# Attention over an image: chunk 0 in three passes, raw q tiles in SBUF, one bound for q, k and v

**Profiler page.** One profiled execution on the slowest core, in us unless ns is written; L12 is line 12 of the kernel. 1 busy time (PEld: TensorE's weight loads), 2 busy tenths in 40 slices (PEclk: granted clock), 3 DMA queues, 4 the chain that ended last, 5 costly groups with the idle time before them and its releaser, 6 DMA issues.

```text
span 434.3 us, 10474 instructions; the slowest of 8 cores (432.5 to 434.3 us)
## 1 busy us (share of the span) xinstructions
PE 410.5 (95%) x3324; PEld 268.6 (62%) x3324; DVE 368.6 (85%) x626; ACT 317.0 (73%) x608; POOL 64.9 (15%) x66
## 2 busy tenths in 40 slices
PE   3778898999999999999999999999999999999995
PEld 1444355665666666666666666666666666666664
DVE  4986786998888999899988998899889998976655
ACT  4738657787887677776877687767777777778893
POOL 5555664112310000000100010001000000000000
PEclk9896999999999999999999999999999999999999
DMA  7700100000000020001100020001000200011201
GB/s 189 240 3 9 37 2 2 2 0 2 2 2 2 0 62 15 2 2 37 38 2 2 20 57 0 2 20 57 2 2 0 76 2 2 2 38 39 72 2 38
DMA packets 9314, 11.75 MB, mean 27 GB/s; under 512 B 3340, under 2 KB 4334, under 8 KB 9262
## 3 DMA queue, kind: packets, MB, share of 16 engines
q1 hardware_dynamic: 9074, 10.89, 9.1%
q10 hardware_dynamic: 188, 0.19, 0.2%
HBM read 7.81 MB, written 3.15 MB: 25 GB/s over the span
## 4 chain that ended last, share of the span: by engine, by line
PE 82%; DVE 8%; issue 4%; DMA 2%; ACT 1%; SPq 1%; DVEq 0%; ACTq 0%
PE acc_bank L615 28%; PE s_bank L590 12%; PE s_bank L578 12%; PE m_bank L496 12%; PE s_bank L579 12%; DVE part_max L906 4%; DVE x_part_max L928 2%; DMA x_stage<-x_parts 2%; PE y_bank L663 1%; PE y_bank L665 1%; PE y_bank L664 1%; PE y_bank L651 1%; DVE p_lo L1025 1%; DVE x_lo L952 1%; DMA k_hi<-max_rows 0%
## 5 line engine op out<-in xcount | busy, mean ns | idle before, releaser
L815 ACT ACTIVATE p_hi<-s_bank 128x512 f16<-128x512 f32 x255 | 151.5, 594 | 87.3 <-PE s_bank L590 87.0
L1025 DVE TENSOR_TENSOR p_lo<-s_bank,p_hi 128x512 f16<-128x512 f32 x247 | 169.3, 685 | 36.8 <-ACT s_bank L823 35.4
L906 DVE TENSOR_REDUCE part_max<-m_bank 128x1 f32<-128x512 f32 x256 | 172.9, 680 | 13.6 <-PE m_bank L496 12.7
L823 ACT ACTIVATE s_bank<-s_bank 128x512 f32<-128x512 f32 x247 | 147.4, 597 | 0.0
L615 PE MATMUL acc_bank<-v_ops,p_hi 128*128 128x193 f16 x1024 | 145.7, 246 | 0.0
L615 PE MATMUL acc_bank<-v_ops,p_lo 128*128 128x97 f16 x1024 | 139.9, 207 | 0.2 <-DVE p_lo L1025 0.2
L615 PEld LDWEIGHTS acc_bank<-v_ops,p_lo 128*128 128x128 f16 x1024 | 98.8, 97 | 16.1 <-issue 4.8
L615 PEld LDWEIGHTS acc_bank<-v_ops,p_hi 128*128 128x128 f16 x1024 | 100.0, 98 | 13.0 <-issue 0.7
L496 PE MATMUL m_bank<-q_hi,k_hi 96*128 96x512 f16 x256 | 97.9, 385 | 5.3 <-DVE part_max L906 2.8
L590 PE MATMUL s_bank<-k_hi,q_hi 98*128 98x512 f16 x255 | 97.0, 380 | 1.3 <-DMA k_hi<-max_rows 1.3
L578 PE MATMUL s_bank<-k_lo,q_hi 96*128 96x512 f16 x255 | 96.7, 379 | 0.0
(11 more groups left out here) (161 smaller groups left out, 270.2 us busy)
## 6 DMA issues: line engine op xcount, KB each, us to landing
x_stage<-x_parts SPq DMA_DIRECT2D x16, 256.0 KB, 7.4
y_sb<-x SPq DMA_DIRECT2D x8, 384.0 KB, 3.6
y<-y_sb SPq DMA_DIRECT2D x14, 192.0 KB, 2.1
y<-y_sb SPq DMA_DIRECT2D x4, 96.0 KB, 1.9
k_hi<-max_rows SPq DMA_DIRECT2D x18, 1.0 KB, 2.0
w_in<-w_parts ACTq DMA_DIRECT2D x1, 144.0 KB, 3.0
w_in<-w_parts SPq DMA_DIRECT2D x1, 144.0 KB, 3.1
k_hi<-k_hi SPq DMA_DIRECT2D x1, 96.0 KB, 2.1
```

Source lines behind the costliest of these rows:

```text
L815: nc.scalar.activation(p_hi[:, g % P_RING, :], s, ACT.Exp, bias=P_SHIFT, scale=exp_scale)
L823: nc.scalar.activation(full, s, ACT.Exp, bias=P_SHIFT, scale=exp_scale).then_inc(p_done, 1)
L906: nc.vector.tensor_reduce(part_max[:, kt, qb:qb + 1], m_bank[number % M_RING][:, :], axis=AX.X, op=ALU.max).then_inc(max_taken, 1)
L1025: nc.vector.tensor_tensor(p_lo[:, g % P_RING, :], s_bank[g % S_RING][:, :], p_hi[:, g % P_RING, :], ALU.subtract).then_inc(p_lo_done, 1)
```

**Starting point.**

- time, median of 3 (lowest to highest): 436.26 us (436.15 to 436.42)
- profiled execution: its time, and the span of its slowest core: 435.96 us, 434.3 us
- spans of the 8 cores: 432.5 to 434.3 us
- busy TensorE / VectorE / ScalarE / GpSimd: 410.5 / 368.6 / 317.0 / 64.9 us
- chain of work that ended last, by engine: TensorE 82%, VectorE 8%, issue 4%, DMA 2%
- granted TensorE clock, 20 to 30, 30 to 35, 35 to 40, 40 to 45 us: 0.90, 0.73, 0.59, 1.00
- TensorE busy in the same stretches: 8.37 of 10, 2.55 of 5, 5.00 of 5, 4.38 of 5 us

**Task.**

```python
t = einsum('bchw,oc->bohw', x, Wt) + bt          # (8, 288, 64, 64)
Q, V, K = t[:, :96], t[:, 96:192], t[:, 192:]    # each (8, 96, N)
score = einsum('bcq,bck->bqk', Q, K) / sqrt(96)
index = softmax(score, axis=1)                   # over q
out = einsum('bcq,bqk->bck', V, index)
y = einsum('bchw,oc->bohw', out, Wd) + bd + x
```

**Patch.** Chunk 0 now takes three passes over q, of 8, 12 and 12 tiles, with the sums of the first two corrected by factors. The tiles q2 to q7 are copied unscaled to SBUF (into the part of x's staging buffer that is free by then) as soon as they are made, and are split from there once the scale is known; before, they waited in PSUM banks, and q4 to q7 were made between the first maxima. One bound serves q, k and v in place of three; ScalarE takes the scale from a register; the two constant rows of q come from a small buffer by DMA instead of a GpSimd memset. The order of the tiles, of the maxima in chunk 0, of GpSimd's work and of VectorE's start is new. The diff, cut to its core:

```diff
-    FIRST_QB = 2
-    PASSES = [(0, 0, KT * FIRST_QB), (0, KT * FIRST_QB, QT)] + [(c, 0, QT) for c in range(1, CHUNKS)]
+    FIRST_QBS = (0, 2, 5, CHUNKS)
+    FIRST = len(FIRST_QBS) - 1
+    PASSES = [(0, KT * a, KT * b) for a, b in zip(FIRST_QBS, FIRST_QBS[1:])] + [(c, 0, QT) for c in range(1, CHUNKS)]
...
+    Y_AT = {(0, 2): ("v", 2), (0, 6): ("v", 3),
+            (1, 1): ("v", 4), (1, 4): ("v", 5), (1, 7): ("k", 2), (1, 10): ("v", 6),
+            (2, 1): ("v", 7), (2, 9): ("k", 3),
+            (3, 2): ("k", 4), (3, 7): ("k", 5), (3, 12): ("k", 6), (3, 17): ("k", 7)}
+    FACTOR_AT = (2, 3)
+    WD_AT = (2, 6)
+    RAW_HI_AT = {(0, 1): 5, (0, 3): 6, (0, 5): 7}
+    RAW_COPY_AT = {(1, 0): 5, (1, 2): 6, (1, 5): 7}
...
-    for i in range(KT - 1):
-        due = BASE[2] - BASE[1] - EARLY_MAXES
-        MAX_AT[0][2 * i] = [(1, EARLY_MAXES + n) for n in range(i * due // (KT - 1), (i + 1) * due // (KT - 1))]
-    pairs = (BASE[2] - BASE[1]) // 2 - AHEAD
-    for i in range(pairs):
-        MAX_AT[1][2 * i] = [(2, n) for n in range(i * MAXES // pairs, (i + 1) * MAXES // pairs)]
+    early = [(p, n) for p in range(1, FIRST) for n in range(BASE[p + 1] - BASE[p])] + [(FIRST, n) for n in range(MAXES)]
+    early = early[EARLY_MAXES:]
+    early_pairs = [(p, r) for p in range(FIRST) for r in range(0, BASE[p + 1] - BASE[p], 2)][:-AHEAD]
+    for i, (p, r) in enumerate(early_pairs):
+        MAX_AT[p][r] = early[i * len(early) // len(early_pairs):(i + 1) * len(early) // len(early_pairs)]
...
     (sync)
+                if j == 4:
+                    sp.wait_ge(row_const_set, 1)
+                    rows = q_hi[L:LS, :].rearrange("r (j n) -> r j n", n=CHUNK)
+                    sp.dma_start(rows, row_const[:, :].unsqueeze(1).broadcast_to([2, CHUNKS, CHUNK]))\
+                        .then_inc(q_rows_in, 16)
...
     (gpsimd)
             for j in range(CHUNKS):
                 pool.wait_ge(x_hi_done, 2 * j + 1)
+                if j >= 1:
+                    pool.wait_ge(xb_lo_done, min(j + 1, CHUNKS - 2))
...
-            nc.gpsimd.memset(q_hi[L:LS, :], 2.0 ** ROW_LOG).then_inc(columns_set, 1)
...
+            copied_v_lo(0)
+            for i in range(2, 5):
+                copy_lo("q", i)
+            copied_v_lo(1)
+            for g in range(4):
+                pool_lo(g)
+            copied_v_lo(2)
+            for g in range(4, 8):
+                pool_lo(g)
+            copied_v_lo(3)
+            copy_lo("k", 1)
+            first_parts(0)
...
     (tensor)
+            make_tile("k", 0)
+            make_tile("q", 0)
             make_tile("v", 0)
-            make_tile("k", 0)
-            make_tile("v", 1)
-            make_tile("q", 0)
-            make_tile("v", 2)
-            make_tile("v", 3)
             make_tile("q", 1)
-            make_tile("v", 4)
-            make_tile("v", 5)
-            make_tile("q", 2)
-            make_tile("v", 6)
+            for i in range(1, CHUNKS - 2):
+                make_tile("v", i)
+                make_tile("q", i + 1)
             turn_stats()
-            make_tile("q", 3)
             spread_stats()
-            make_tile("v", 7)
+            make_tile("v", CHUNKS - 2)
+            make_tile("q", CHUNKS - 1)
+            make_tile("v", CHUNKS - 1)
             max_product(0, 0)
             max_product(0, 1)
             turn_v(0)
-            max_product(0, 2)
-            make_tile("q", 4)
...
     (scalar)
+            def raw_to_sbuf(i):
+                act.wait_ge(raw_made, i - FIRST_RAW + 1)
+                act.wait_ge(xa_lo_done, i - FIRST_RAW + 1)
+                act.wait_ge(x_max_done, i - FIRST_RAW + 1)
+                nc.scalar.activation(raw_q(i), tile_bank("q", i)[0:L, :], ACT.Copy).then_inc(raw_out, 1)
+
+            def raw_hi(i):
+                act.wait_ge(raw_out, i - FIRST_RAW + 1)
+                nc.scalar.activation(q_hi[0:L, cols(i)], raw_q(i), ACT.Copy, scale=half_scale)\
+                    .then_inc(tile_hi_done, 1)
...
                 if j >= 2:
                     v_to_sbuf(j - 2)
-            for i in range(CHUNKS - 2, CHUNKS):
-                v_to_sbuf(i)
+                if j - 1 >= FIRST_RAW:
+                    raw_to_sbuf(j - 1)
+            v_to_sbuf(CHUNKS - 2)
+            raw_to_sbuf(CHUNKS - 1)
             act.wait_ge(scale_step, HALVES_KNOWN)
+            nc.scalar.reg_load(half_scale, to_half[0:1, 0:1].bitcast(I32))
             tile_hi("k", 0)
             tile_hi("q", 0)
+            v_to_sbuf(CHUNKS - 1)
             tile_hi("q", 1)
-            tile_hi("q", 2)
+            raw_hi(2)
             turned_v_hi(0)
...
     (vector)
-            for j in range(CHUNKS - 1):
-                if j == 0:
-                    dve.wait_ge(x_ones_set, 1)
+            dve.wait_ge(x_ones_set, 1)
+            for j in range(CHUNKS - 2):
                 xb_lo(j)
                 x_maximum(j)
-                if j == 1:
+                if j == 0:
                     weight_bounds()
-            x_maximum(CHUNKS - 1)
+            for j in range(CHUNKS - 2, CHUNKS):
+                x_maximum(j)
             x_all_maximum()
-            xb_lo(CHUNKS - 1)
+            for j in range(CHUNKS - 2, CHUNKS):
+                xb_lo(j)
             find_scales()
+            for n in range(4):
+                take_max(0, n)
             held_lo("k", 0)
-            take_max(0, 0)
-            take_max(0, 1)
-            held_lo("q", 0)
-            for n in range(2, KT * FIRST_QB):
+            for n in range(4, KT * FIRST_QBS[1]):
                 take_max(0, n)
             join_max(0)
             split_max(0)
+            held_lo("q", 0)
             held_lo("q", 1)
             for n in range(EARLY_MAXES):
                 take_max(1, n)
```

More of the change, by code:

```diff
@@ L74, in attention_conv_kernel @@
     PASS_OF = [p for p, (_, first, end) in enumerate(PASSES) for _ in range(first, end)]
-    QK = [(name[0], int(name[1:])) for name in "k0 q0 q1 q2 q3 q4 q5 q6 q7 k1 k2 k3 k4 k5 k6 k7".split()]
+    QK = [(name[0], int(name[1:])) for name in "k0 q0 q1 q2 q3 q4 k1 q5 q6 q7 k2 k3 k4 k5 k6 k7".split()]
     FROM_PSUM = 3
+    FIRST_RAW = 2
+    RAWS = CHUNKS - FIRST_RAW
+    TILES_MADE = [(name[0], int(name[1:])) for name in "k0 q0 q1 k1 k2 k3 k4 k5 k6 k7".split()]
     TILE_BANK = {"k0": "s0", "q0": "s1", "q1": "s2", "q2": "a0", "q3": "a1", "q4": "a0", "q5": "a1", "q6": "a0",
                  "q7": "a1"}
[L82 to L89, removed]
+    Y_USES = [(name[0], int(name[1:])) for name in "v0 v1 k1 v2 v3 v4 v5 k2 v6 v7 f0 k3 k4 k5 k6 k7".split()]
+    Y_AT = {(0, 2): ("v", 2), (0, 6): ("v", 3),
[3 rows of a table added]
+    FACTOR_AT = (2, 3)
+    WD_AT = (2, 6)
+    RAW_HI_AT = {(0, 1): 5, (0, 3): 6, (0, 5): 7}
+    RAW_COPY_AT = {(1, 0): 5, (1, 2): 6, (1, 5): 7}
     EARLY_MAXES = 4
@@ L106, in attention_conv_kernel @@
             MAX_AT[at[0]][at[1]] = [(p + 2, 2 * i), (p + 2, 2 * i + 1)]
-    JOIN_AT = [BASE[1] - 1] + [BASE[p + 1] - BASE[p] - 2 * AHEAD - 1 for p in range(1, LAST_PASS)]
+    JOIN_AT = [BASE[p + 1] - BASE[p] - 2 * AHEAD - 1 for p in range(LAST_PASS)]
     def maxima_at(p, r):
         due = MAX_AT[p].get(r - r % 2, ())
-        if p == 0:
-            return (due[0:1], due[1:2], due[4:5]) if r % 2 == 0 else (due[2:3], due[3:4], due[5:])
-        return due[r % 2:r % 2 + 1], (), due[2:] if r % 2 else ()
+        return due[r % 2:r % 2 + 1], due[2 + r % 2:3] if r % 2 == 0 else due[3:]
     POOL_LO = list(range(BASE[1]))
-    POOL_BEHIND = {("k", 2): [0], ("k", 3): [1, 2], ("k", 4): [3, 4], ("v", 2): [5, 6]}
     TURN_AT = [QT - 8] * LAST_PASS + [6]
@@ L155, in attention_conv_kernel @@
         stat_max = sb("stat_max", [P, 1])
[L156 to L160, removed]
+        stat_diag = sb("stat_diag", [P, 3])
+        stat_all = sb("stat_all", [P, 3])
+        bound = sb("bound", [P, 1])
+        inverse_bound = sb("inverse_bound", [P, 1])
+        to_half = sb("to_half", [P, 1])
+        v_to_half = sb("v_to_half", [P, 1])
         v_power = sb("v_power", [P, 1])
@@ L221, in attention_conv_kernel @@
         tile_made = sem("tile_made")
+        raw_made = sem("raw_made")
+        raw_out = sem("raw_out")
         tile_hi_done = sem("tile_hi_done")
@@ L275, in attention_conv_kernel @@
         HALVES_KNOWN = 7
-        S_SCALE_KNOWN = 8
-        V_POWER_KNOWN = 9
+        V_HALVES_KNOWN = 8
+        S_SCALE_KNOWN = 9
+        V_POWER_KNOWN = 10
         def half_cols(a):
@@ L293, in max_cols, with raw_q @@
         def max_cols(p):
-            return cols(0 if p <= 1 else p)
+            return cols(0 if p < FIRST else p)
+        def raw_q(i):
+            return x_stage[0:L, i - FIRST_RAW, 0, :]
         def tile_bank(kind, i):
@@ L427, in pool_lo @@
                                         ALU.subtract).then_inc(pool_lo_done, 1)
[L429 to L454, removed]
@@ L455, in _, with first_parts @@
-            copied_v_lo(CHUNKS - 1)
+            def first_parts(p):
+                for half in range(2):
```

(126 more changed lines are left out.)

171 lines of the change are left out of this document (85 added, 86 removed).

**Predicted.** TensorE was taken as the bound after about 70 us, so only the stretch before could move: 3.5 us from the earlier row plus 1 us of wait, 4.5 us off 436.26 us, gave 431.8 us, range 428.0 to 436.0.

**Effect.** New time over old: 1.0146, so slower.

The changed kernel takes 442.54 us (median of 4, 441.95 to 443.1) against 436.2 us: a ratio of 1.0146, 95% interval 1.0131 to 1.0161. It is 6.3 us slower. The profiled execution took 441.95 us, with spans of 438.6 to 440.4 us on the eight cores. One execution of a later variant, the changed kernel with two passes, was slow on one die only (503.15 us, granted clock 0.82 to 0.87 on its cores) and is left out of that variant's time.

A forecast was written before the change was run, and what follows sets the result against it.

The forecast's parts named there:

- a wait of 1 us that goes: Chunk 0, ahead of the second pass: the wait for the maxima, about 1 us, was to go.
- the early row: Start of the kernel: the rows of the first maxima, sent at 44.26 us before, were to leave about 3.5 us earlier.
- the removal of q4 to q7 from between the first maxima: Between the first maxima: q tiles made earlier, so 6.2 us with one split of 0.75 us ahead, 2.5 us less.
- I keep: Whole kernel: 3.5 + 1 = 4.5 us of the 436.26 us were to be kept, giving 431.8 us.
- The stretch after 70 us has TensorE as its bound: After about 70 us: TensorE busy 39.39 of 40 us between 80 and 120 us, VectorE close behind at 37.12.
- The scales come 1 us earlier: Ahead of the scales: 1.5 us back from the diagonal, perhaps 1 us from VectorE, less about 1.5 us; net 1 us.
- The term for the diagonal: Ahead of the scales: VectorE's diagonal took 1.69 us beside GpSimd's memset; with that gone, 1.5 us back.
- The first eight maxima take 6.2 us, and their row leaves 3.5 us earlier: First product to eighth maximum: 6.2 us instead of 8.7, 2.5 us less; the row about 3.5 us earlier.
- VectorE's denser passes cost 3.9 us a pair of tiles: Chunk 0, passes 1 and 2: 3.7 maxima and 3.9 us a pair of tiles, against 3.2 and 3.5 us before.
- The strongest way to the other side: 14 tiles ahead of the scales at lower clock: scales 3 us later, denser passes 3 us more, 438 us; slower 0.15.
- a cheaper first pass: Chunk 0, pass 0: fewer maxima in return for the denser passes 1 and 2; no size given.

**Why the prediction was wrong.**

The forecast was 431.8 us, 4.5 us faster; the kernel took 442.54 us, 6.3 us slower than 436.2 us. The 4.5 us were a row of maxima that leaves 3.5 us earlier and a wait of 1 us that goes, all of it kept to the end. Counted at the tiles of the slowest cores, the first scores came 1.4 us later, chunk 0 took 2.4 us longer (63.9 us from tile 0 to 32, 61.5 before) and chunk 1 another 2.4 us. What failed is the early row; the removal of q4 to q7 from between the first maxima, counted as pure gain; "I keep", as the lead into the second pass was mostly work put off; and the k tiles, which the sum left out.

**The main cause is TensorE's clock: 2.7 to 3.0 of the 6.3 us.** Before, the matmuls of the tiles q4 to q7 ran between the first column maxima, and filled the time in which TensorE waits for VectorE to reduce each product (0.68 us a reduction). The change makes those tiles ahead of the scales. The prediction counted only the time they took there. Between the first maxima TensorE is then busy 3.15 of 5 us (35 to 40 us), and the granted clock falls to the lower level (1.2 GHz) from about 41 to 54 us: 0.50 in that stretch, where it was 1.00 before, with 28 matmuls in 13.2 us instead of 44. With 26 dummy matmuls of 384 columns put in that place, and nothing else but a wait for ScalarE's raw copies, the clock stays at 1.00, the ninth tile of scores comes at 63.0 us instead of 66.1, and the kernel takes 439.52 us. That is 3.0 us less between the times and 2.7 us by the ratios to the kernel before (1.0146 and 1.0083). The waits ahead of the fall are short; in the changed kernel from 35 to 41.2 us, and the first product behind it:

```profile
PE m_bank L528 <- ACT q_hi L802: 1.1, 1, 1.1
PE m_bank L528 <- DVE part_max L958: 0.8, 3, 0.3
...
41.27 1.19 PE L528 MATMUL m_bank<-q_hi,k_hi 96*128 96x512 f16 x2 [0.87 <-DVE part_max L958]
```

(total us, times, longest us). Four waits of 1.9 us in all stand ahead, and the clock fell in the fifth, of 0.87 us. The Trainium skill, in "TensorE: Matmul & The Clock Gate", section "HAM oscillation — how this bites in real kernels", tells of the clock falling where matmuls wait for a DMA; the trace agrees on the effect, with waits on VectorE and ScalarE in the place of the DMA. The Trainium skill, in the same page's section "Loop structure matters more than you think", says that a VectorE copy out of PSUM does not cool TensorE between dense groups of matmuls; here the groups are single products, and the trace shows the clock at 0.50.

**The second cause is where the tiles of k are made.** The prediction left them out. Before, k2 to k4 were made in the first pass of chunk 0, where TensorE had room (busy 3.90 and 4.22 of 5 us from 45 to 55 us); after, k4 and k5 fall into chunk 1, where TensorE is busy all the time (38.00 of 38 us from 109 to 147 us), and each puts off the next tile of scores by about 1.2 us. One of them in the changed kernel:

```profile
115.81 0.38 PE L626 MATMUL s_bank<-k_hi,q_hi 98*128 98x512 f16 x1
...
116.06 0.59 PE L549 MATMUL y_bank<-x_hi,wa_hi 128*96 128x512 f32 x1
...
117.19 0.40 PE L563 MATMUL y_bank<-x_lo,wa_hi 128*96 128x512 f32 x1
117.43 0.39 PE L613 MATMUL s_bank<-k_lo,q_hi 96*128 96x512 f16 x1
```

With the dummies and the k tiles where they had been, the kernel takes 437.63 us, a ratio to before of 1.0028 against 1.0083 with the dummies alone: 0.55%, 2.4 us, or 1.9 us between the times (chunk 1 wins 2.4 us and chunk 0 gives 0.5 us back). Making only k4 and k5 earlier, without the dummies, brought 441.52 us, which cannot be told from the changed kernel.

**What is left** of the loss is 0.28%, 1.2 us (1.0 us between the two times), and its cause was not shown by a run. The timelines place it ahead of the scores: in that last kernel tile 0 comes 2.0 us later than before the change (49.8 against 47.7 us on the slowest cores), while chunk 0 and chunk 1 take as long as before (61.4 and 35.4 us; 61.5 and 35.4).

Point by point:

- *The stretch after 70 us has TensorE as its bound.* Right for chunk 1 and later, where TensorE is busy without a break and the tiles come at the same pace in both kernels but for the k tiles. In the last two passes of chunk 0 VectorE appears to set the pace: from 66 to 109 us it is busy 39.12 of 43 us in the changed kernel, a pair of tiles takes what VectorE's own work on it was counted at (3.9 us), and TensorE's waits there are all for VectorE's reductions:

```profile
PE m_bank L528 <- DVE part_max L958: 2.7, 6, 1.0
```

- *The scales come 1 us earlier.* The term for the diagonal was right: with GpSimd's memset gone it took 0.23 us instead of 1.69. But the scales came at 32.0 us, 0.2 us earlier. TensorE could not transpose the maxima before the 14 tiles ahead of it, the last of which waited 1.63 us for VectorE's x_lo of the two late chunks; these two took 2.36 us beside GpSimd's own, where others took 0.68 us each.
- *The first eight maxima take 6.2 us, and their row leaves 3.5 us earlier.* This step failed by 4.5 us: the row left 1.0 us later. The length was nearly right: 36.77 to 43.26 us, 6.5 us. The start was not: the first product came 2.7 us later than before. Two things stood ahead of it. ScalarE copied raw q7 ahead of the first split; with the split put ahead of that copy the first product came at 35.5 us, and the kernel took 441.53 us, at most a small part of the loss. It could not come sooner, as TensorE makes v6, q7 and v7 ahead of it, to 35.7 us, where before the change it made only v7 there, to 32 us. Part of that ran at half the clock, 0.50 from 31 to 34 us on the slowest core. Three cores of the same execution kept 1.00 from 30 to 35 us; their tile 0 came at 47.8 to 48.4 us, on the other five at 48.4 to 49.1. No run took this stretch away; it is there in the kernel with the dummies too (0.67 from 30 to 35 us).
- *VectorE's denser passes cost 3.9 us a pair of tiles, and the gain ahead of them is kept.* The cost was right: tiles 8 to 32 took 47.0 us, 3.9 us a pair (before 40.0 us, 3.3 a pair, where the forecast had counted 3.5). "I keep" failed: a lead of 3.2 us at tile 8 turned into 3.8 us behind at tile 32, as VectorE entered the second pass with about 27 maxima done instead of 32. By the forecast's own prices the twelve pairs were 4.8 us dearer, which it set against a cheaper first pass without a price; they were 7.0 us dearer, and the first pass 4.5 us cheaper (17.0 us from tile 0 to 8, 21.5 before). With the dummies the lead at tile 8 was 6.2 us, and it was lost as well: 1.0 us behind at tile 32. So the lead was for the most part work put off. The wait ahead of the second pass did go (1.35 us for the row of maxima before), but TensorE now waited 2.04 us for VectorE just before it.
- *The strongest way to the other side: ScalarE's raw copies make the 14 tiles run at the lower clock.* The clock was named, but in the wrong place. Those tiles ran at full clock from about 13.6 us (matmuls of 0.39 us, 0.63 us up to then); it fell twice behind them, from about 31 to 34 us and between the maxima from about 41 to 54 us.

The third pass, the largest part of the change, is no cause of the loss. With dummies and the k tiles back, three passes took 437.63 us and two passes 440.77 us, 3.1 us more. On the cores that kept the full clock in both, the pass itself is worth about 1.6 us; the rest is a fall of the clock with two passes.

**To carry to other kernels.**

Before work is moved away from TensorE's waits, look at what the waiting engine is left with: here single matmuls between reductions, with waits of 0.2 to 1.1 us, ended with the clock at 0.50, and what came behind ran at half speed for 13 us, until after a stretch in which TensorE was busy all the time (5.00 of 5 us from 50 to 55 us). Read the granted clock and the count of matmuls beside the busy share, and put work that has to be done anyway (here tiles of q and k) into such stretches, rather than where TensorE has no slack. A schedule that opens a pass earlier by putting off reductions has only borrowed the time, if the engine that reduces is the one that sets the pace of the next pass. Read the clock on every core: the cores of one execution differed here, and those that kept the full clock show what the rest of a change is worth.

**What the runs showed of the hardware.**

VectorE's smallest operations became long beside GpSimd. Forming the two rows of maxima (4 columns each) took 1.05 and 0.99 us in the first pass of the changed kernel, each ending as one of GpSimd's two operations ended (the second starts at 60.21 us):

```profile
59.09 2.27 POOL L447 TENSOR_TENSOR p_lo<-x_stage,p_hi 128x512 f16<-128x512 f32 x2 [0.34 <-ACT x_stage L865]
...
59.22 1.05 DVE L971 TENSOR_SCALAR max_rows<-neg_max 128x4 f16<-128x4 f32 x1 [0.17 <-DVE neg_max L963]
...
60.38 0.99 DVE L974 SCALAR_TENSOR_TENSOR max_rows<-neg_max,max_rows 128x4 f16<-128x4 f32 x1
...
62.12 0.38 PE L528 MATMUL m_bank<-q_hi,k_hi 96*128 96x512 f16 x1 [2.04 <-DVE part_max L958]
```

Before the change the same two operations, for the rows of the second pass, took 0.17 and 0.16 us, with GpSimd idle from 64.8 to 66.8 us:

```profile
66.08 0.17 DVE L919 TENSOR_SCALAR max_rows<-neg_max 128x4 f16<-128x4 f32 x1 [0.18 <-DVE neg_max L911]
66.36 0.16 DVE L922 SCALAR_TENSOR_TENSOR max_rows<-neg_max,max_rows 128x4 f16<-128x4 f32 x1
```

The Trainium skill, in "SBUF — State Buffer", section "Who interferes with whom", says that a VectorE instruction with two inputs in SBUF contends with a GpSimd instruction that reads SBUF, and that one in a two-port mode and a GpSimd instruction shut each other out for the whole instruction, whichever was issued first. The trace agrees, with 0.99 us for the second operation, which has two inputs in SBUF; the first, of 1.05 us, fits too, but no trace shows the mode that it ran in. TensorE's wait of 2.04 us is for the reduction that follows on VectorE. What these waits cost in the end was not tried.

Dummy matmuls cost little here where TensorE waits: 26 of them put off the first tile of scores by 0.2 us (49.3 against 49.1 us) and made the kernel 3.0 us faster. Where the clock is lost differs from core to core: after the change it read 1.00 from 30 to 35 us on three cores and 0.66 to 0.68 on the other five.
